# Mixture of adapters on 256 rows at once, with the timetable set anew, in a woven encoder, state-space and expert kernel

### What does this kernel compute?

```python
# encoder, 4 layers: x = x + attn(norm(x)) @ Wo;  x = x + relu(norm(x) @ W1) @ W2;  final layer norm
# mixture of adapters (8 adapters of rank 16):
gate = softmax(xt @ gate_w.T)                      # n x 8
base = xt @ weight.T                               # n x 256
t    = einsum('nh,erh->ner', xt, lora_U)           # n x 8 x 16
lora = einsum('ne,eor,ner->no', gate, lora_V, t)   # n x 256
out  = base + lora / 16
# state-space layer: h = h * exp(d * A) + (d * u) * B;  y = sum over 16 states of h * C, then a gate, W_out and norms
# mixture of experts: the best of 8 experts for each row, 320 rows at most for each, relu(x @ w1) @ w2
```

### Which lines change?

The mixture works on both tiles of a group at once. The weights in `fw` are laid out anew: 256 columns of the base weight, then for each adapter its 16 columns and its gate column, 136 in all. `fm` is now only these 136 columns, for two tiles side by side in one bank (272 columns). Softmax works on 2 x 8 gates at a time, the maximum is subtracted by DVE instead of by the bias of the exponential, and one operation makes `gt` for both tiles, 256 columns wide, with the factor 1/16 in it. Both transposes go to one bank and one copy. The base product, 256 columns for each tile, moves behind the transposes and into the bank of `gfv`, which both tiles share; one copy of 512 columns takes the result. `gt` lives in the tile of the constant `two`, which has been copied to `ones2` before.

The timetable is set anew: the mixture's pieces go by `MIXED` and end 8.79 earlier in the tail, `ENC[2]`, `UNIT[1]` to `UNIT[3]`, `PRE[2]` and `PRE[3]` come 8.79 earlier, `ENC[3]`, `UNIT[4]` to `UNIT[7]` and `PRE[4]` to `PRE[7]` 45.81 earlier. `LOAD` falls from 17.18 to 10.44, `MADE` rises from 89.54 to 117.7, `TAILS` falls from 2.34 to 0.71, which puts the work on the experts' first weights into unit 6 instead of the passage to unit 7. Further constants move by a few tenths.

```diff
-ENC = (5.71, 458.78, 1135.1, 1852.99)
+ENC = (5.71, 458.78, 1126.31, 1807.18)
...
-MADE = 89.54
+HEAD_LN = (-58.0, -58.52, -47.96, -48.0)
+
+MADE = 117.7
 STRIDE = 24.99
 
-AHEAD_AT = (0.0, 24.52, 25.0, 28.0, 31.0, 34.0, 36.66, 39.66, 42.66)
-LOAD = 17.18
-
-TAIL = (-22.29, -11.51, 2.49, 25.19)
-
-TAILS = 2.34
-UNIT = (510.45, 838.18, 1177.56, 1535.91, 1898.76, 2253.97, 2590.42, 2747.63)
+AHEAD_AT = (0.0, 24.52, 24.66, 28.43, 30.57, 34.37, 37.03, 40.1, 43.59)
+LOAD = 10.44
+
+TAIL = (-21.92, -11.51, 2.57, 25.73)
+
+
+MIXED = (16.0, 16.8, 18.28, 20.0, 21.21, 21.91, 23.71, 24.71, 25.41, 27.61, 28.71, 30.21, 31.21, 33.21, 34.21)
+
+TAILS = 0.71
+UNIT = (510.45, 829.39, 1168.77, 1527.12, 1852.95, 2208.16, 2544.61, 2701.82)
 STEP = (4.5, 4.5, 4.1, 4.5, 4.38, 4.5, 2.2, 3.64)
-PRE = (439.0, 681.85, 1117.45, 1374.6, 1831.3, 2069.97, 2526.67, 2636.45)
...
+PRE = (439.76, 681.85, 1108.66, 1365.81, 1785.49, 2024.16, 2480.86, 2590.64)
...
@@ -200,9 +203,8 @@
         vx = [sbt(phase1, f"vx{i}", [128, 2, 129]) for i in range(3)]
         zz = [sbt(phase1, f"zz{i}", [128, 2, 8]) for i in range(3)]
         fa = [sbt(phase1, f"fa{i}", [128, 512]) for i in range(3)]
-        gs = [sbt(phase1, f"gs{i}", [128, 32]) for i in range(2)]
-        gt = sbt(phase1, "gt", [128, 128])
-        ft = sbt(phase1, "ft", [128, 128])
+        gs = [sbt(phase1, f"gs{i}", [128, 34]) for i in range(2)]
+        gt, ft = C["two"], sbt(phase1, "ft", [128, 256])
         fsb = sbt(phase1, "fsb", [128, 2 * D])
         xb = [sbt(phase1, f"g{g}xb", [128, 2, D]) for g in range(4)]
         xh = [sbt(phase1, f"g{g}xh", [128, 2, D]) for g in range(4)]
@@ -582,39 +584,51 @@
             def mix(g):
                 for b in range(NB):
                     r, j = 4 * b + g, norm(b, MIX)
-                    yield tail(b, g, 0.0) + 16.0
+                    yield tail(b, g, 0.0) + MIXED[0]
                     bank, freed = ring.take()
                     where["trg", r] = bank
                     ins = transposes(bank, xh[g], by_t, freed, ((f"lna_g{g}", j + 1),))
                     ins.then_inc(S("trg"), 1)
                     ring.give(bank, S("gh"), r + 1)
+                    yield tail(b, g, 0.0) + MIXED[2]
+                    bank, freed = ring.take()
+                    where["fm", r] = bank
+                    if freed:
+                        pe.wait_ge(*freed)
+                    pe.wait_ge(S("gh"), r + 1)
+                    if r == 0:
+                        pe.wait_ge(S("d_c2"), 16)
                     for t in range(2):
-                        i, at = 2 * r + t, tail(b, g, 0.0) + 18.0 + 9.0 * t
-                        yield at
-                        mixed, freed = ring.take()
-                        where["fm", i] = mixed
-                        if freed:
-                            pe.wait_ge(*freed)
-                        pe.wait_ge(S("gh"), r + 1)
-                        if i == 0:
-                            pe.wait_ge(S("d_c2"), 16)
                         for kk in range(2):
-                            ins = pe.matmul(mixed[:, 0:392], xh[g][:, t, kk * 128:(kk + 1) * 128], C["fw"][:, kk, :],
-                                            start=(kk == 0), stop=False, skip_group_check=True)
-                        ins.then_inc(S("fm"), 1)
-                        yield at + 5.5
-                        bank, freed = ring.take()
-                        where["ggT", i] = bank
-                        if freed:
-                            pe.wait_ge(*freed)
-                        pe.wait_ge(S("gd"), 2 * i + 2)
-                        pe.transpose(bank[:, 0:128], gt[:], C["ident"][:]).then_inc(S("ggT"), 1)
-                        ring.give(bank, S("gft"), i + 1)
-                        yield at + 8.5
-                        pe.wait_ge(S("gft"), i + 1)
-                        pe.matmul(mixed[:, 0:D], ft[:], C["fv"][:], start=False, stop=True,
-                                  skip_group_check=True).then_inc(S("gfv"), 1)
-                        ring.give(mixed, S("gxo"), i + 1)
+                            ins = pe.matmul(bank[:, t * 136:(t + 1) * 136], xh[g][:, t, kk * 128:(kk + 1) * 128],
+                                            C["fw"][:, kk, D:D + 136], start=(kk == 0), stop=(kk == 1))
+                    ins.then_inc(S("fm"), 1)
+                    ring.give(bank, S("gd"), 2 * r + 2)
+                    yield tail(b, g, 0.0) + MIXED[6]
+                    bank, freed = ring.take()
+                    where["ggT", r] = bank
+                    if freed:
+                        pe.wait_ge(*freed)
+                    pe.wait_ge(S("gd"), 2 * r + 2)
+                    for t in range(2):
+                        ins = pe.transpose(bank[:, t * 128:(t + 1) * 128], gt[:, t * 128:(t + 1) * 128], C["ident"][:])
+                    ins.then_inc(S("ggT"), 1)
+                    ring.give(bank, S("gft"), r + 1)
+                    yield tail(b, g, 0.0) + MIXED[8]
+                    bank, freed = ring.take()
+                    where["gfv", r] = bank
+                    if freed:
+                        pe.wait_ge(*freed)
+                    for t in range(2):
+                        for kk in range(2):
+                            pe.matmul(bank[:, t * D:(t + 1) * D], xh[g][:, t, kk * 128:(kk + 1) * 128], C["fw"][:, kk, 0:D],
+                                      start=(t == 0 and kk == 0), stop=False, skip_group_check=True)
+                    pe.wait_ge(S("gft"), r + 1)
+                    for t in range(2):
+                        ins = pe.matmul(bank[:, t * D:(t + 1) * D], ft[:, t * 128:(t + 1) * 128], C["fv"][:],
+                                        start=False, stop=(t == 1), skip_group_check=True)
+                    ins.then_inc(S("gfv"), 1)
+                    ring.give(bank, S("gxo"), r + 1)
 
             def unit_input():
                 for u in range(NU):
@@ -966,31 +980,34 @@
                     v.wait_ge(S("lna_" + key), norm(b, MID) + 1)
                     v.wait_ge(S(f"d_x{g}"), loads(b, 3))
                     xs_ready["mix", b, g] = own.tick(add_summed(xb[g], xh[g], xb[g], s1[g]))
-                    for t in range(2):
-                        i = 2 * r + t
-                        bank, g8 = where["fm", i], gs[i % 2]
-                        yield tail(b, g, 0.0) + 20.5 + 9.0 * t
-                        v.wait_ge(S("fm"), i + 1)
-                        n = own.tick(v.tensor_reduce(g8[:, 16:17], bank[:, 384:392], AX.X, ALU.max))
-                        v.wait_ge(S("dve"), n)
-                        v.tensor_scalar(g8[:, 17:18], g8[:, 16:17], -1.0, None, ALU.mult).then_inc(S("gd"), 1)
-                        yield tail(b, g, 0.0) + 22.0 + 9.0 * t
-                        v.wait_ge(S("gex"), i + 1)
-                        n = own.tick(v.tensor_reduce(g8[:, 18:19], g8[:, 0:8], AX.X, ALU.add))
-                        v.wait_ge(S("dve"), n)
-                        n = own.tick(v.reciprocal(g8[:, 19:20], g8[:, 18:19]))
-                        v.wait_ge(S("dve"), n)
-                        n = own.tick(v.tensor_scalar(g8[:, 8:16], g8[:, 0:8], g8[:, 19:20], 1.0 / 16, ALU.mult, ALU.mult))
-                        v.wait_ge(S("dve"), n)
-                        if i:
-                            v.wait_ge(S("ggT"), i)
-                        v.tensor_tensor(gt[:].rearrange("p (e r) -> p e r", e=8),
-                                        bank[:, 256:384].rearrange("p (e r) -> p e r", e=8),
-                                        g8[:, 8:16].unsqueeze(2).broadcast_to([128, 8, 16]), ALU.mult).then_inc(S("gd"), 1)
-                    yield tail(b, g, 0.0) + 37.5
-                    v.wait_ge(S("gxo"), 2 * r + 2)
+                    g8, bank = gs[r % 2], where["fm", r]
+                    mixed = bank[:, 0:272].rearrange("p (m r) -> p m r", r=17)
+                    gates = bank[:, 0:272].rearrange("p (t e r) -> p t e r", t=2, r=17)[:, :, :, 16]
+                    over = lambda x: x.unsqueeze(2).broadcast_to([128, 2, 8])
+                    by_expert = lambda x: x.rearrange("p (t e) -> p t e", t=2)
+                    yield tail(b, g, 0.0) + MIXED[3]
+                    v.wait_ge(S("fm"), r + 1)
+                    n = own.tick(v.tensor_reduce(g8[:, 32:34], gates, AX.X, ALU.max))
+                    v.wait_ge(S("dve"), n)
+                    v.tensor_tensor(by_expert(g8[:, 0:16]), gates, over(g8[:, 32:34]), ALU.subtract).then_inc(S("gd"), 1)
+                    yield tail(b, g, 0.0) + MIXED[5]
+                    v.wait_ge(S("gex"), r + 1)
+                    n = own.tick(v.tensor_reduce(g8[:, 32:34], by_expert(g8[:, 0:16]), AX.X, ALU.add))
+                    v.wait_ge(S("dve"), n)
+                    n = own.tick(v.reciprocal(g8[:, 32:34], g8[:, 32:34]))
+                    v.wait_ge(S("dve"), n)
+                    n = own.tick(v.tensor_tensor(by_expert(g8[:, 16:32]), by_expert(g8[:, 0:16]), over(g8[:, 32:34]),
```

(48 more changed lines are left out.)

43 lines of the change are left out of this document (21 added, 22 removed).

### What did one profiled run look like?

One profiled execution on the slowest core, in us unless ns is written; L12 is line 12 of the kernel. 1 busy time (PEld: TensorE's weight loads), 2 busy tenths in 40 slices (PEclk: granted clock), 3 DMA queues, 4 the chain that ended last, 5 costly groups with the idle time before them and its releaser, 6 DMA issues. The chain is left out here.

```text
span 2953.3 us, 38435 instructions
## 1 busy us (share of the span) xinstructions
PE 2349.8 (80%) x12052; PEld 1868.2 (63%) x12052; DVE 1958.9 (66%) x4243; ACT 1629.9 (55%) x3695; POOL 1744.6 (59%) x1971
## 2 busy tenths in 40 slices
PE   6999997798979857888988757979798666746498
PEld 5888884586858735776777635858687432211297
DVE  4343234677577776886488665785777779789465
ACT  4565665575555655667375544756565555533243
POOL 1111122496558873996278853975498757578255
PEclk8999998899979978999999877999898877767599
DMA  4546223222223132232213222232221212413142
GB/s 151 190 150 212 82 69 120 81 89 81 88 68 108 43 120 71 79 119 62 108 33 111 79 79 93 59 109 63 96 90 44 68 59 71 151 31 92 56 168 78
DMA packets 124469, 274.78 MB, mean 93 GB/s; under 512 B 9277, under 2 KB 64189, under 8 KB 114668
## 3 DMA queue, kind: packets, MB, share of 16 engines
...
## 5 line engine op out<-in xcount | busy, mean ns | idle before, releaser
L1775 POOL TENSOR_TENSOR sb_sc<-sb_bc,sb_du 128x512 f32<-128x512 f32 x512 | 662.0, 1296 | 145.6 <-issue 51.9
L1788 POOL TENSOR_TENSOR sb_ya<-sb_ya,sb_sc 128x512 f32<-128x512 f32 x416 | 535.7, 1289 | 70.3 <-DVE sb_sc L1072 70.2
L577 PE MATMUL ps<-sb_w,sb_fa 128*128 128x256 f32 x2048 | 488.2, 381 | 3.1 <-ACT sb_fa L1410 2.9
L577 PEld LDWEIGHTS ps<-sb_w,sb_fa 128*128 128x128 f32 x2048 | 373.9, 191 | 47.9 <-ACT sb_fa L1410 3.6
L1532 ACT ACTIVATE ps<-sb_dl,sb_aneg 128x512 f32<-128x512 f32 x512 | 352.9, 690 | 89.4 <-DVE sb_sc L1072 80.7
L1062 DVE TENSOR_TENSOR_SCAN ps<-ps,sb_sc 128x512 f32<-128x512 f32 x256 | 313.5, 1225 | 95.0 <-ACT ps L1532 92.5
L1062 DVE TENSOR_TENSOR_SCAN ps<-ps,sb_hl,sb_sc 128x512 f32<-128x512 f32 x256 | 330.2, 1290 | 64.9 <-ACT ps L1532 61.9
L1072 DVE TENSOR_TENSOR sb_sc<-ps,sb_bc 128x512 f32<-128x512 f32 x512 | 345.9, 676 | 0.0
L1410 ACT ACTIVATE sb_fa<-ps,sb_b1n 128x256 f32<-128x256 f32 x512 | 211.6, 466 | 147.2 <-PE ps L372 146.3
L699 PE MATMUL ps<-sb_sc,sb_pack 128*128 128x512 f32 x192 | 152.8, 927 | 110.9 <-DVE sb_sc L1072 110.7
L1664 POOL TENSOR_SCALAR sb_g_rs<-sb_g_ss 128x2 f32<-128x2 f32 x148 | 30.0, 203 | 343.9 <-ACT sb_g0xh L1298 121.8
...
## 6 DMA issues: line engine op xcount, KB each, us to landing
sb_bc<-b_and_c SPq DMA_DIRECT2D x128, 512.0 KB, 4.9
...
expert_in<-sb_bb SPq DMA_DIRECT2D x5, 1032.0 KB, 13.6
```

Of the source, the lines that this page charges most:

```text
L577: ins = pe.matmul(acc[:, v * D:(v + 1) * D], fa[i % 3][:, h * 256 + v * 128:h * 256 + (v + 1) * 128], w2[:, 2 * f + h, :], start=(f == 0 a ...
L1775: p.tensor_tensor(db[m % RING], bc[:, i % 3, 0, :], du[:, c, :], ALU.mult).then_inc(S("bm"), 1)
L1788: p.tensor_tensor(ya[:, c, :], ya[:, c, :], db[m % RING], ALU.add).then_inc(S("ad"), 1)
```

### How long did it take before?

| What | Value |
|---|---|
| Time, median of 3 runs | 2959.35 us (2957.74 to 2961.9) |
| Profiled execution, its own time | 2954.62 us |
| Its span, first to last instruction | 2953.3 us |
| Busy: PE, PEld, DVE | 80%, 63%, 66% |
| Busy: ACT, POOL | 55%, 59% |
| Mean granted clock of TensorE | 0.876 |

### Faster or slower?

Faster: a run takes 1.5% less time than it did.

| What | Before | After |
|---|---|---|
| Median, first comparison | 2960.62 us (2957.74 to 2968.41, 4 runs) | 2915.82 us (2913.93 to 2925.87, 4 runs) |
| The same, taken once more | 2956.97 us (2945.99 to 2966.36, 11 runs) | 2917.79 us (2907.2 to 2926.04, 6 runs) |
| Profiled execution, its span | 2954.62, 2953.3 us | 2916.91, 2915.6 us |

The ratio is 0.9851 with a 95% interval of 0.9822 to 0.9881, and 0.9868 (0.9841 to 0.9894) the second time. Forecast were 2916 us and 43 us of gain; 45 and 39 were measured. So the total was right. Its terms were not, and most of what follows is about that.

The account below looks back on a forecast made before the run. No engine is full (PE leads with 80%); steps share a nearly full load and passages are chains of waits. -33 - 7 - 6 + 2 + 1 = -43 us from 2959.35 gives about 2916 us, forecast 2900 to 2930, range 2888 to 2946.

Parts of the forecast that it names:

- The order around unit 3 and encoder 3: Passage from unit 3 to 4: planned 37.02 shorter, preparation starting before unit 3's end; net gain 33 us.
- unit 0 to 1's 25.1: Real minus planned length of passage 0 to 1, added to 37.8 planned for passage 3 to 4: 62.9 us.
- I take 7 us off for both together: Unit 3's last steps: cost of the moved-in convolution and the `px` wait on DVE, 7 us, bounds 0 and 14.
- Rival 1: Waits move into unit 3, DVE standing before scans at preparation stages; passage gain halved to 17, 2933 us, chance 0.20.
- the signs named: New profile: passage 3 to 4 60 to 66 us, unit 3 at most 10 longer, early `px` load, later units unchanged.
- Rival 4: Encoder layers beside unit 1 and encoder 3's first: PE waits 3.5 us at 16 places; 2972 us, chance 0.06.
- Units 1 to 3 earlier: Units 1 to 3 and encoder 2 come 8.79 earlier in the plan; gain 7 us, bounds 0 and 8.8.
- The mixture in the other batches: Batches 0 and 3: the second tile's round falls away; gain 6 us for both, bounds 0 and 15.
- The size of the round: Each group's mixture chain: the second tile's round that falls away was taken as 7 us.
- PE's weight loads: `fm` and base products: eight further weight loads a group, 6.2 us over 16 groups, 2 us of cost taken.
- Table loads: ACT in unit 3: unit 4's Silu between exponentials, at most four more loads of 1.283 us; 1 us of cost taken.
- SP in batch 0, `MADE`, the experts, the tenths: Later `px` load in batch 0, later input work, experts' weights moved to unit 6, small shifts: each valued at 0.

Follow-up runs that it names:

- further6: The changed kernel with encoder 3, units 4 to 7 and their preparations planned another 6 earlier: 2919.37 us, ratio 0.9868 to the kernel before.
- unit4_back: The changed kernel with encoder 3, units 4 to 7 and their preparations planned 37.02 later: 2926.19 us, ratio 0.9882 to the kernel before.
- base_thrice: The changed kernel with each group's eight base products issued three times over: 2962.88 us, ratio 1.0012 to the kernel before.
- unit1_back: The changed kernel with encoders 2 and 3, units 1 to 7 and preparations 2 to 7 planned 8.79 later: 2924.71 us, ratio 0.9869 to the kernel before.
- mixture_alone: The changed kernel with every timetable constant but `MIXED` as in the kernel before: 2950.79 us, ratio 0.9967 to the kernel before.

### Why the prediction came out as it did

**The order around unit 3 and encoder 3: -33 forecast, -8 to -10 measured (-9 to -12 by the traces). This term failed, in two steps.** The first was the passage: "unit 0 to 1's 25.1, the passage whose planned distance (39.7) is nearest, which gives 62.9". It is 71.8 to 72.8, and outside the bounds of 44.5 to 68.6. The excess over plan rose here from 27.8 to 34.0 (in passage 0 to 1 it stayed at 25), so one passage's excess was no measure of another's. Why it rose stays open: `further6` takes 6 more off the plan and the passage follows by 5 to 6. That is 9 of the missing 24. The second was "I take 7 us off for both together". Unit 3 stretched by 8 to 10 against the kernel before and by 11 to 12 against `unit4_back` (221.5 to 232.5 and 233.9), up to near the bound of 14; and unit 4, which the prediction expected "shifted, as long as before", by 4 to 8: PE is busy for 195.6 us in it (192.0 the second time) instead of 189.6 (`unit4_back`), so it seems that a part of encoder 3 that the passage held before lies beside its steps. "If DVE's idle time takes all of it" was the wrong way to read 51.8 us of idle time: 51.0 are idle with 10.5 us more work. And PE's work, which the term left out, is felt there almost at full length (`base_thrice`).

Rival 1 named this place and the halved gain, but not the mechanism: DVE didn't stand in front of `px`, and its idle time in unit 3 didn't grow. Of the signs named, the load of `px` ahead of unit 3's end and at most 10 us more in unit 3 came, 60 to 66 us for the passage did not, and units 4, 6 and 7 were not as long as before. Rival 4's longer layers are absent: between L936 of following layers (L922 before) encoder 1 has 107, 147 and 137 us (before 107, 147, 138), and encoder 3's first layer 110.5 (before 110.8). One row was read wrongly: PE's idle time of 15.69 us ends at 1725.75, 7 us behind unit 3's last scan, so only about half of it lies before the end of unit 3.

**Units 1 to 3 earlier: -7 forecast, 7 to 9 measured by the medians and the traces, 0 to 5 by the ratios.** Right as far as the traces go. Passage 0 to 1 took 8 to 8.7 less, of which this shift is about 5 (`unit1_back`); the rest of that passage's gain comes from the other changes.

**The mixture in the other batches: -6, with +2 and +1 against it; -10 measured** for the mixture with everything it adds, in all batches. The size of the round, 7 us, was too small (10.8 a group), and most of it isn't felt; the net stays within the bounds. How the 10 divide between the shorter chain and PE's smaller work, next, no run shows.

**PE's weight loads: +2, which was a wrong sum with a wrong share.** The eight further instructions did not add 6.2 us. Added up over the timeline, `fm` took 58.8 us before (128 products), and the two kinds of product together take 60.7 after (256), about 2 us more. The rows that I used all run at a granted clock of 1.00, and the one of 136 columns is a row of four from another place. At that clock eight of them take 1.09 us in the mixture, 0.136 each and not 0.18; over all 16 groups the mean is 0.197, because 7 of the 16 rows ran at 0.50:

```profile
1718.65 1.09 PE L603 MATMUL ps<-sb_pack,sb_g3xh 128*128 128x136 f32 x8
```

And the products with `fv` fell from 25.8 to 16.5 us (L615 before, L628 after): 21 of the 64 ran at the clock of 0.50 before and none now, with the base products right in front of them. So the mixture's work on PE became less, 94.9 to 84.6 us (88.4 in `mixture_alone`). At 0.8 us a us these 6.5 us would be 5 of the 10 that `mixture_alone` gave, an estimate, and the opposite of my sign. The reason for the share was wrong as well: "ahead of the wait for `ft`, where PE had nothing to do" holds for the group's own chain, but not for the encoder's and the units' products queued behind it.

**Table loads: +1.** No further one came: 69 rows of them against 71. The Trainium skill, page "ScalarE: Activation LUTs", would have set 10.6 us for four, as an estimate, of which no run here shows one. The trace doesn't agree with its price either: a single load is 1.283 us here as before, and of 68 loads each starts within 0.02 us of the end of the instruction before it and 49 are followed by the next within 0.02 us.

**SP in batch 0, `MADE`, the experts, the tenths: 0; some 11 to 14 us measured for `LOAD` and the small constants together.** SP moved earlier and not later: the store of group 2 comes at 470.44 and no longer at 490.65, and the load of `px` right behind it at 470.91, 8.3 earlier than before; 5.6 of these come from an encoder 0 that is ahead by as much at its fourth layer (L936 at 372.5, L922 before at 378.1). I valued at nothing what I hadn't costed, and which of these constants give the 11 to 14 us stays open.

So -33, -7, -3 and 0 became about -9, -8, -10 and -13. The sum of -43 came out at -39 to -45 by luck: 24 us too much in the first term were made up by some 20 too little in the mixture and the small constants.
